# Products of zeros, two orders of work on TensorE and a shared weight split in a vision tower

## The edit

- The first products of zeros are 9 of 128 columns by 128 columns in place of 17 of 64 columns. Nine products of 16 by 16 columns are added ahead of the wait for gathered tokens.
- The second projections (of head pair 1) come before the fifth values, on TensorE and in ScalarE's evictions. The first fill of the expert rows waits for the moves of the values.
- The transposes of the first expert's rows stand after two of the four last down products of the shared expert, not ahead of them.
- For the last routed expert, ScalarE writes the high part of the down weights in two halves; VectorE writes the low part of the first half, GpSimd that of the second. Waits for the first half are added on TensorE and on the DMA queue.
- Before the last part, `merge(0)` stands ahead of `back_gate_up(2)`.

```diff
@@ sync
             sp.wait_ge(s["const_set"], 4)
+            sp.wait_ge(d_vm[0], 64)
+            sp.wait_ge(d_vm[1], 96)
             fill_rows(0)
...
+            sp.wait_ge(s["dn0_lo"], 2)
             reload("dn", NX, KH // 2)
@@ gpsimd
-            def down_low(e, rows=KH):
+            def down_low(e, rows=KH, first=0):
                 pool.wait_ge(hi_e["dn"], e + 1)
-                for k in range(0, rows, 2):
+                for k in range(first, rows, 2):
...
-                    down_low(e + 1)
+                    down_low(e + 1, first=KH // 2 if e + 1 == E else 0)
@@ scalar
-            v_evac(4)
             q_evac(3)
             k_evac(3)
+            v_evac(4)
...
-                    piece_high("dn", e + 1)
+                    if e + 1 < E:
+                        piece_high("dn", e + 1)
+                    else:
+                        down_high(0, E, s["dn0_hi"])
+                        down_high(1, E, hi_e["dn"])
@@ vector
-            def shared_down_low(i, ready, done):
+            def half_down_low(i, ready, done, n=1):
                 h = slice(2 * W1 + i * W1 // 2, 2 * W1 + (i + 1) * W1 // 2)
-                dve.wait_ge(ready, 1)
+                dve.wait_ge(ready, n)
                 sub(wl[:, h], ws[:, h], wh[:, h]).then_inc(done, 1)
...
+                    if final:
+                        half_down_low(0, s["dn0_hi"], s["dn0_lo"], 2)
                     gate(0)
@@ tensor
             def keep_clock(n, b=3, cols=P):
 
                 for _ in range(n):
-                    mm(bank(b, cols), zero[:], zero[:, 0:cols], start=True, stop=True)
+                    mm(bank(b, cols)[0:cols, :], zero[:, 0:cols], zero[:, 0:cols], start=True, stop=True)
 
             pe.wait_ge(s["const_set"], 1)
-            keep_clock(17, cols=P // 2)
+            keep_clock(9)
...
                     if p == 0:
-                        for g in (2, 3, 4):
-                            if g == 3:
-                                pe.wait_ge(s["d_xv"], 80)
-                            for n in range(2):
-                                value(g, n)
+                        for n in range(2):
+                            value(2, n)
+                        keep_clock(9, 6, 16)
+                        pe.wait_ge(s["d_xv"], 80)
+                        for n in range(2):
+                            value(3, n)
...
                     project(p + 1, 1, 0)
                     project(p + 1, 1, 1)
+                    if p == 0:
+                        for n in range(2):
+                            value(4, n)
...
-            turn_rows(1)
             pe.wait_ge(s["gate_mul"], FRONT - 1)
             for u in range(KH, FRONT):
+                if u == FRONT - 2:
+                    turn_rows(1)
                 down(0, u, first=u == KH)
...
                     pe.wait_ge(lo_e["dn"], e + 1)
+                    if e == E:
+                        pe.wait_ge(s["dn0_lo"], 2)
...
+                merge(0)
                 back_gate_up(2)
-                merge(0)
```

More of the change, by code:

```diff
@@ L844, in piece_high, with down_high @@
                 a.activation(piece(wh, n, rows), piece(ws, n, rows), ACT.Copy).then_inc(hi_e[n], 1)
-            def shared_down_high(i, done):
+            def down_high(i, e, done):
                 h = slice(2 * W1 + i * W1 // 2, 2 * W1 + (i + 1) * W1 // 2)
-                act.wait_ge(d_e["dn"], 32)
+                act.wait_ge(d_e["dn"], e * 16 + 32)
                 a.activation(wh[:, h], ws[:, h], ACT.Copy).then_inc(done, 1)
@@ L858, in _ @@
             act.wait_ge(s["wo_mm"], 4)
-            shared_down_high(0, s["dn0_hi"])
+            down_high(0, 0, s["dn0_hi"])
             def silu(e, u):
@@ L901, in _ @@
                     high(1, 1)
-                    shared_down_high(1, hi_e["dn"])
+                    down_high(1, 0, hi_e["dn"])
                 if u in (4, 6):
@@ L1385, in _ @@
                     centre(1, 1)
-                    shared_down_low(0, s["dn0_hi"], s["dn0_lo"])
+                    half_down_low(0, s["dn0_hi"], s["dn0_lo"])
                 if u == 1:
@@ L1401, in _ @@
                 if u == 4:
-                    shared_down_low(1, hi_e["dn"], lo_e["dn"])
+                    half_down_low(1, hi_e["dn"], lo_e["dn"])
                 if u == 6:
@@ L1595, in _ @@
                     dense_expert(e)
+                v.memset(small[:, 17:18], 0.0).then_inc(s["dn0_lo"], 1)
                 piece_low("g0", NX)
```

## The program it belongs to

```python
h = tok(x, W_lin, b_lin, class_token, position_embeddings)     # patches @ W_lin.T
h = h + attn(layernorm(h), w_q, w_k, w_v, w_o, rel_bias_table) # softmax(q k + bias) v, 16 heads
h = h + ffn(layernorm(h), router_w, w_gate, w_up, w_down, sw_gate, sw_up, sw_down)
        # per expert: (silu(x wg) * (x wu)) wd, the two best of 7 weighted, plus the shared one
h = h + recur(layernorm(h), W_delta, b_delta, W_value, b_value) # state = (1-d)*state + d*v
h = h + mix(layernorm(h), W_r, W_k, W_v, mu_r, mu_k)            # sigmoid(r) * (relu(k)^2 @ W_v)
```

## Baseline

| | before |
|---|---|
| time, median of 3 | 311.8 us |
| time of the profiled execution | 313.78 us |
| its span | 312.0 us |
| TensorE busy | 302.7 us, 97% |
| TensorE weight loads | 282.3 us, 91% |
| VectorE, ScalarE busy | 187.3 us each, 60% |
| GpSimd busy | 157.9 us, 51% |
| chain that ended last, on TensorE | 79% |

### Its profile

The page is one execution under the profiler, slowest core; times in us unless marked ns, Lnnn a source line. Parts: engine busy times, 40 slices in busy tenths (PEclk is TensorE's granted clock), DMA queues, the critical chain, the costliest instruction groups (busy, mean ns, idle before and its releaser), DMA issues.

```text
span 312.0 us, 7410 instructions
## 1 busy us (share of the span) xinstructions
PE 302.7 (97%) x3098; PEld 282.3 (91%) x3098; DVE 187.3 (60%) x367; ACT 187.3 (60%) x326; POOL 157.9 (51%) x144
## 2 busy tenths in 40 slices
PE   8999999998999999989999999999999998999895
PEld 8886979998999999989999999999999998986673
DVE  1268444675554787755727775664738595746862
ACT  4358435776646585546787665757566463578661
POOL 7003363565633133557758495867685886100333
PEclk9999999999999999999999999999999999999999
DMA  7936825365241521649683838384857642000002
GB/s 255 408 118 104 204 60 147 116 170 171 75 128 31 173 69 69 201 128 304 237 237 118 277 101 302 109 278 154 268 168 225 205 157 86 22 4 0 1 0 82
DMA packets 32433, 46.49 MB, mean 149 GB/s; under 512 B 6966, under 2 KB 18838, under 8 KB 32395
## 3 DMA queue, kind: packets, MB, share of 16 engines
q1 hardware_dynamic: 29994, 42.16, 43.2%
q0 software_dynamic: 960, 2.43, 2.4%
q10 hardware_dynamic: 1440, 1.38, 1.5%
HBM read 38.22 MB, written 5.71 MB: 141 GB/s over the span
## 4 chain that ended last, share of the span: by engine, by line
PE 79%; DVE 7%; issue 3%; DMA 3%; ACT 3%; POOL 2%; another core or an unknown queue 1%; SPq 1%; ACTq 0%; DVEq 0%; POOLq 0%
PE ps L1697 18%; PE ps L1699 18%; PE ps L1698 18%; PE ps L2082 6%; PE ps L1869 3%; PE ps L1719 3%; PE ps L1849 2%; PE ps L1705 2%; PE ps L1712 2%; PE ps L1727 2%; POOL expert_rows L630 2%; PE ps L1834 1%; DMA c_region<-xn_split 1%; PE ps L1994 1%
## 5 line engine op out<-in xcount | busy, mean ns | idle before, releaser
L1697 PE MATMUL ps<-c_region,w_hi 128*128 128x224 f32 (+2 forms) x304 | 88.5, 291 | 0.0
L1699 PE MATMUL ps<-c_region,w_lo 128*128 128x224 f32 (+2 forms) x304 | 85.5, 281 | 0.0
L1698 PE MATMUL ps<-c_region,w_hi 128*128 128x224 f32 (+2 forms) x304 | 85.5, 281 | 0.0
L569 POOL TENSOR_TENSOR w_lo<-w_stage,w_hi 128x512 fp32r<-128x512 f32 x30 | 47.3, 1596 | 33.2 <-ACT w_hi L844 33.2
L1697 PEld LDWEIGHTS ps<-c_region,w_hi 128*128 128x128 f32 x304 | 58.4, 192 | 0.6
L1698 PEld LDWEIGHTS ps<-c_region,w_hi 128*128 128x128 f32 x304 | 58.4, 192 | 0.4
L1699 PEld LDWEIGHTS ps<-c_region,w_lo 128*128 128x128 f32 x304 | 58.3, 192 | 0.0
L844 ACT ACTIVATE w_hi<-w_stage 128x1024 fp32r<-128x1024 f32 (+1 forms) x42 | 49.7, 1196 | 3.1 <-DVE v_region L1544 2.6
L1122 DVE TENSOR_TENSOR c_region<-s_region,c_region 128x448 fp32r<-128x448 f32 (+1 forms) x44 | 37.1, 845 | 15.2 <-ACT c_region L976 11.6
L576 POOL TENSOR_TENSOR w_lo<-w_stage,w_hi 128x512 fp32r<-128x512 f32 x28 | 38.0, 1388 | 9.0 <-ACT w_hi L844 9.0
L1697 PE MATMUL ps<-xn_split,w_hi 128*128 128x296 f32 x128 | 39.5, 308 | 1.2 <-DVE s_region L1432 1.2
(11 more groups left out here) (183 smaller groups left out, 574.4 us busy)
## 6 DMA issues: line engine op xcount, KB each, us to landing
w_stage<-in_w_gate SPq DMA_DIRECT2D x17, 512.0 KB, 4.9
w_stage<-in_w_up SPq DMA_DIRECT2D x17, 512.0 KB, 4.5
w_stage<-in_w_down SPq DMA_DIRECT2D x7, 1024.0 KB
expert_rows<-blank_rows SPq DMA_DIRECT2D x4, 448.0 KB, 3.8
v_region<-in_blocks SPq DMA_DIRECT2D x6, 272.0 KB, 4.4
w_stage<-in_w_down SPq DMA_DIRECT2D x3, 512.0 KB
v_region<-expert_rows SPq DMA_DIRECT2D x1, 1344.0 KB, 9.0
expert_out<-v_region ACTq DMA_DIRECT2D x6, 224.0 KB, 4.2
```

Source lines behind the costliest of these rows:

```text
L569: w = g.tensor_tensor(wl[:, r], ws[:, r], wh[:, r].bitcast(F32), ALU.subtract)
L1697: mm(o, a_h, b_h, start=start, stop=False)
L1698: mm(o, a_h, b_l, start=False, stop=False)
L1699: return mm(o, a_l, b_h, start=False, stop=stop)
```

## On the chip

Change in run time: -0.82%.

The changed kernel takes 308.43 us (median of 11, 308.12 to 310.22) against 311.32 us for the kernel before beside it: a ratio of 0.9918, 95% interval 0.989 to 0.9946. That is 2.9 us off; the prediction took 4.2 us off the 311.8 us that it started from.

A forecast was written before the change was run, and what follows sets the result against it. TensorE, at 97% of the span, was taken to bound the kernel. From 311.8 us: 3.3 (start), 0.5 (clock), 0.4 (merge) and 0.2 (projections) off, 0.2 (transposes) added, giving 307.6 us, range 304.9 to 310.9.

The forecast's parts named there:

- The zeros end sooner: Start of TensorE's stream: 18 weight-load-bound records take 4.0 us, ending near 5.0 us, so real work starts 3.3 us sooner.
- The clock's part: Early products: denser zeros may bring the 2.4 GHz level forward, up to 2 us off; chance 0.4, counted 0.5 us.
- The second projections ahead of the fifth values: Projections and values on TensorE: the new projection order may save 0.2 us.
- zeros that gain nothing: Strongest opposite case: wide products take 0.43 us a record, late fifth values delay the first contexts a microsecond: 313.0 us.
- The moved transposes: Last down products: the 0.81 us wait is covered, but a new wait for the split eats that gain, plus 0.2 us.
- The small zeros: Ahead of the gathered tokens: they only fill the 0.4 us wait.
- The merge sooner: Ahead of the third product: the merge takes about 0.4 us of the 1.2 us wait.
- The split of the last down weights: Last routed expert's down weights: the split falls in idle time, 0 us.

## Afterwards

### Why the prediction was near, and where its steps missed

The main cause of the gain is the start of TensorE's stream. Nine wide products of zeros (128 columns) in place of seventeen narrow ones (64 columns), with nothing else changed, took 307.0 us against 311.26 us, a ratio of 0.9854. The later moves give a part of that back: the whole change took 308.43 us, a ratio of 0.9918, and its fastest execution is slower than the slowest with the wide zeros alone. The rest of the change with the narrow zeros put back took 314.54 us, a ratio of 1.0095. The two parts do not simply add up, as 4.3 us won and 3.3 us lost would leave 1.0 us and not 2.9: the rest costs more behind narrow zeros, where six of nine executions had a low mean clock, than behind wide ones, where two of eleven had.

- **The zeros end sooner: right.** I took a record to be bound by its weight load at either width, 18 records to take 4.0 us, and real work to start 3.3 us sooner. They took 4.2 us, their weight loads 3.91 us without a gap, with 64 columns as with 128, and the first block started at 4.98 us and not 8.29.
- **The clock's part: right in kind, too small.** I gave the upper clock level a chance of 0.4 of coming sooner, up to 2 us, and counted 0.5 us. It came sooner in all four traces with nine wide zeros: the first block's eight records took 2.1 to 2.45 us, against 4.15 us before. With the 3.3 us that makes the lead of 5.1 us, against 3.8 in my sum. Nine narrow zeros, as short as the wide ones, leave those records at 3.2 to 3.3 us, so about 1 us of it goes with the width. Most of the whole lead goes with the smaller number of zeros: with both later moves put back the kernel took a ratio of 0.989 with nine narrow ones and 0.9859 with nine wide ones, intervals overlapping.
- **The second projections ahead of the fifth values: wrong.** I counted 0.2 us won. A 0.2 us wait for ScalarE did go, but the step that failed is the one that looked at TensorE's order and the eviction, and not at what the evicted rows still need: a move by DMA to other partitions. The move lands at 49.98 us and TensorE waits 1.2 us for it. With the fifth values alone put back that wait is gone and the kernel took 306.8 us against 310.59 us: a ratio of 0.9881 in place of 0.9918, about 1 us (an estimate from the two ratios, whose intervals overlap). I had named this wait, but only together with zeros that gain nothing. It can also cost more than its length: with the narrow zeros put back, in the one trace of an execution with a low mean clock, the granted clock was 0.50 to 0.68 behind the wait, from 56 to 60 us, and that stretch took 1.6 us longer than in the changed kernel. I had nothing of that.
- **The moved transposes: right mechanism, too small.** I forecast a new wait that eats the gain, 0.2 us lost in all. TensorE's stretch from the shared expert's last gate or up product to the first product of a routed expert took 5.45 to 5.50 us in the four traces with the transposes moved and 4.80 to 5.15 us in the four without: 0.3 to 0.7 us longer. The wait at the last down product is 0.84 us; the sum had no term for the 0.29 us ahead of the first, which the old wait had hidden.
- **The small zeros: near.** I let them only fill the wait for gathered tokens. They take 0.55 us against a wait of 0.4.
- **The merge sooner: wrong.** I counted 0.4 us of a 1.2 us wait. That wait stands in one of the two traces with the old order, in which ScalarE stood 4.25 us for something the trace doesn't show. With the old order and wide zeros alone the same stretch takes 121.26 us, with the new one 121.28 to 121.31: nothing.
- **The split of the last down weights: zero, as I had it.** It lies in that same stretch, 121.26 us without it and 121.28 to 121.31 with it. No run parts it from the merge: what is shown is that the two together change nothing there. The first fill of the expert rows, which now waits for the moves of the values and had no term in the sum, left no wait on TensorE once the fifth values were put back.

So the terms missed both ways, and what the start gave beyond the sum (1.3 us in the traces) was less than what the later moves took. That the total came out within 1 us of the forecast owes something to luck: the misses partly cancelled. The Trainium skill, in "TensorE: Matmul & The Clock Gate", section "What's actually happening", says that the point of the clock's rise varies between executions, with where in a free-running window the first product lands. This case agrees: behind the same nine wide zeros the same eight records took 2.11 to 2.45 us in four traces, and behind seventeen narrow ones 4.15 us in one trace and 3.93 us in another.

### What to carry to other kernels

Products that only warm the engine should end when the first data lie there; here that was worth more than their width, and wide ones cost no more than narrow ones. What decides is when the real stream starts and at which clock level. Before a piece of work is moved later on the busiest engine, follow what it feeds through every stage, DMA included, to the wait at the far end. And a wait read from one execution is a candidate, not a cost: look for it in a second trace before counting on it.

### What was not expected of the hardware

- With the narrow zeros put back and all else of the change kept, the clock fell soon after a thin stretch: TensorE worked 0.81 us between 53 and 55 us, and the granted clock was 0.62, 0.50, 0.50 and 0.68 in the four microseconds from 56. Of 30 executions with the wait that makes this stretch, 13 show a low mean clock, 11 of 19 behind narrow first zeros and two of 11 behind wide ones; why the others don't was not found.
- The column of the granted clock reads 1.00 in the first 14 us of the trace of before, where the products run at half their later rate (0.52 against 0.28 us a record). At the start of an execution the level is to be read from durations.
- A product of zeros of 64 columns takes no less time than one of 128: 0.22 and 0.23 us a record.
- TensorE's wait without a shown releaser, at the scores of a middle head pair or just behind them, was 0.99 us before, 0.4 to 0.7 us in five other traces, 1.3 us in one and absent in one. Its cause stays open.
